# Two-layer graph network with residual norms: every second residual sum moved from TensorE to VectorE, the finishing chain run per pair of tiles, small weights and table units placed later

**Trace summary.** The page is one execution under the profiler, slowest core; times in us unless marked ns, Lnnn a source line. Parts: engine busy times, 40 slices in busy tenths (PEclk is TensorE's granted clock), DMA queues, the critical chain, the costliest instruction groups (busy, mean ns, idle before and its releaser), DMA issues.

```text
span 2701.5 us, 38105 instructions
## 1 busy us (share of the span) xinstructions
PE 2296.3 (85%) x9984; PEld 1660.2 (61%) x9984; DVE 1921.1 (71%) x4209; ACT 1658.3 (61%) x3517; POOL 1834.6 (68%) x1827
## 2 busy tenths in 40 slices
PE   8888899999999999999985777777787777777777
PEld 3467666777777777777754555555565555555543
DVE  9995766565555556555562788888888888888887
ACT  4596466666666666666645566665666656666643
POOL 1005777777777777777745777777777777777743
PEclk9998899999999999999996788877888887788888
DMA  5204457744444444445455455555454554455535
GB/s 156 85 5 154 114 151 182 241 154 161 155 161 154 161 138 158 158 154 162 150 122 164 138 140 139 140 142 145 139 139 137 143 146 139 139 139 139 143 93 161
DMA packets 177390, 387.50 MB, mean 143 GB/s; under 512 B 42285, under 2 KB 106483, under 8 KB 170658
## 3 DMA queue, kind: packets, MB, share of 16 engines
q0 software_dynamic: 83888, 233.09, 30.7%
q1 hardware_dynamic: 86242, 99.05, 12.5%
q10 hardware_dynamic: 7056, 52.99, 5.0%
HBM read 302.96 MB, written 82.03 MB: 143 GB/s over the span
## 4 chain that ended last, share of the span: by engine, by line
PE 46%; DVE 16%; POOL 16%; issue 13%; DMA 6%; DVEq 2%; ACT 1%; SPq 0%; ACTq 0%; POOLq 0%; PEldq 0%
PE ps L1676 18%; PE ps L1793 11%; PE ps L1728 9%; POOL region L1275 8%; POOL region L1320 7%; DVE nodes L883 4%; DMA region<-ha_d,idx_t 3%; PE ps L1776 3%; DMA region<-y_d,edge_z 2%; DVE region L872 2%; DVE nodes L766 2%; PE ps L1810 1%; PE ps L1645 1%; PE ps L1847 1%; PE ps L1845 1%
## 5 line engine op out<-in xcount | busy, mean ns | idle before, releaser
L1275 POOL DMA_INDIRECT region<-y_d,edge_z x856 | 877.3, 1025 | 425.7 <-issue 241.7
L1320 POOL DMA_INDIRECT region<-ha_d,idx_t x880 | 896.9, 1019 | 303.4 <-issue 245.1
L766 DVE TENSOR_TENSOR nodes<-ps,nodes 128x512 f32 x856 | 592.0, 692 | 466.6 <-PE ps L1676 332.9
L1676 PE MATMUL ps<-region 128*128 128x256 f32 x3424 | 798.1, 387 | 40.5 <-DVE nodes L766 21.1
L1676 PEld LDWEIGHTS ps<-region 128*128 128x128 f32 x3424 | 654.1, 193 | 204.5 <-issue 90.5
L1793 PE MATMUL ps<-region 128*128 128x264 f32 x1760 | 617.1, 482 | 124.5 <-DVE nodes L883 120.6
L1793 PEld LDWEIGHTS ps<-region 128*128 128x128 f32 x1760 | 356.4, 228 | 300.5 <-DVE nodes L883 219.5
L883 DVE TENSOR_TENSOR nodes<-ps,nodes 128x264 f32 x880 | 374.4, 425 | 98.3 <-DVE nodes L883 48.3
L1447 ACT ACTIVATE region<-iota_n,edge_z 128x256 f32<-128x256 f32 x856 | 365.7, 501 | 61.0 <-PE ps L1676 57.0
L1728 PE MATMUL ps<-region,edge_z 128*128 128x512 f32 x784 | 360.0, 592 | 3.8 <-ACT region L1489 2.6
L1542 ACT ACTIVATE region<-region,ones 128x512 f32<-128x512 f32 x220 | 159.2, 724 | 271.0 <-PE ps L1793 265.6
(11 more groups left out here) (261 smaller groups left out, 1862.1 us busy)
## 6 DMA issues: line engine op xcount, KB each, us to landing
ha_d<-region ACTq DMA_DIRECT2D x49, 1056.0 KB
region<-near_d SPq DMA_DIRECT2D x55, 512.0 KB, 5.4
region<-ha_d,idx_t POOLq DMA_INDIRECT x880, 3.2
region<-y_d,edge_z POOLq DMA_INDIRECT x856
edge_z<-level_d SPq DMA_DIRECT2D x55, 136.0 KB, 3.9
kl_d<-region SPq DMA_DIRECT2D x8, 903.0 KB, 14.1
edge_z<-kl_d SPq DMA_DIRECT2D x55, 129.0 KB, 2.2
y_d<-edge_z SPq DMA_DIRECT2D x25, 256.0 KB, 3.2
```

Source lines behind the costliest of these rows:

```text
L766: v.tensor_tensor(into, ps[:, u, :], into, ALU.add).then_inc(added0, 1)
L1275: g.indirect_dma_start(rows0[c % RING][:, u, :], None, y_d, bass.IndirectOffsetOnAxis(ap=y_idx[:, k:k + 1], axis=0), bounds_check=node_bou ...
L1320: g.indirect_dma_start(rows[s][:, k, :], None, ha_rows, bass.IndirectOffsetOnAxis(ap=idx_t[:, B * b + k:B * b + k + 1], axis=0), bounds_ch ...
L1676: mm = t.matmul(ps[:, u, h * D:(h + 1) * D], lhsT=sel0[c % SEL][:, u, h * P:(h + 1) * P], rhs=rows0[c % RING][:, u, :], start=True, stop=True)
```

**Old kernel.**

| | before |
|---|---|
| median (range), 3 runs | 2703.39 us (2702.83 to 2703.39) |
| profiled execution, its own time | 2703.39 us |
| its span | 2701.5 us |
| busy PE / PEld | 2296.3 / 1660.2 us |
| busy DVE / ACT / POOL | 1921.1 / 1658.3 / 1834.6 us |
| mean granted TensorE clock | 0.896 |
| 400 to 700 us: PE, DVE, POOL busy of 300 | 292.17, 180.59, 233.05 us |
| 2660 to 2680 us: PE, DVE, ACT, POOL busy of 20 | 20.00, 18.60, 11.20, 12.33 us; DMA share 0.98 |

**Task.**

```python
nb = segment_sum((x @ w1)[dst], src, N)     # first layer: gathers at dst, sums into src
x = layernorm(x + relu(x @ w0 + nb))
h_all = einsum('nf,rof->rno', x, W)                         # 8 tables of 256
s = leaky(score_src[type, src] + score_dst[type, dst])      # 8 heads
w = softmax of s over the edges of each dst (with max(.., 0) as peak)
x = layernorm(x + segment_sum(h_all[type, src] * w, dst, N)) # second layer
```

**Modification.** In the last stage, odd steps no longer go through TensorE: `add_first` adds the residual to `res` in SBUF on VectorE, and statistics and output read `res`. Even steps keep TensorE's sum, in four PSUM banks. GpSimd's `finish` runs once for every step, with operands of width 2 (it was once for two steps, of width 4), and each tile is stored by a DMA of its own as soon as it is made. In the first layer, `turn_nodes` and `table_unit` stand two groups later, the first `normalise` too, and TensorE's `small_weights` comes behind the second group of columns, not ahead of the first. A semaphore `sum_made` is added (its declaration is left out here).

```diff
@@ -317,12 +317,12 @@
         den = view(region, o, NT, H); o += NT * H
         rden = view(region, o, NT, H); o += NT * H
         res = [view(region, o + 2 * D * h, 2, D) for h in range(8)]; o += 16 * D
-        fin = [view(region, o + 2 * D * n, 2, D) for n in range(4)]; o += 8 * D
-        minus_mean = [view(region, o + 4 * n, 4) for n in range(2)]; o += 8
-        shift = [view(region, o + 4 * n, 4) for n in range(2)]; o += 8
-        moments_at = [view(region, o + 8 * n, 4, 2) for n in range(2)]; o += 16
-        veps_at = [view(region, o + 4 * n, 4) for n in range(2)]; o += 8
-        rstd_at = [view(region, o + 4 * n, 4) for n in range(2)]; o += 8
+        fin = [view(region, o + D * h, D) for h in range(8)]; o += 8 * D
+        minus_mean = [view(region, o + 2 * h, 2) for h in range(4)]; o += 8
+        shift = [view(region, o + 2 * h, 2) for h in range(4)]; o += 8
+        moments_at = [view(region, o + 4 * h, 2, 2) for h in range(4)]; o += 16
+        veps_at = [view(region, o + 2 * h, 2) for h in range(4)]; o += 8
+        rstd_at = [view(region, o + 2 * h, 2) for h in range(4)]; o += 8
 
 
 
...
@@ -412,14 +412,14 @@
 
         def turn_at(t):
 
-            return done_at(t) + (5 if t < BK - 1 else 7)
+            return done_at(t) + (7 if t < BK - 1 else 9)
 
         LATE = 25
         assert all(done_at(t) < NG for t in range(BK)) and done_at(BK - 2) == NG - 1
 
         def unit_at(t, k):
 
-            return done_at(t) + (6 if t < BK - 1 else 14) + 8 * k // 10
+            return done_at(t) + (8 if t < BK - 1 else 16) + 8 * k // 10
 
         def units_of(t):
 
...
@@ -828,7 +828,7 @@
                 for t in range(BK):
                     if g == done_at(t) + 1:
                         node_sums(t, jobs[t])
-                    if g == done_at(t) + 4:
+                    if g == done_at(t) + 6:
                         normalise(t)
 
 
...
@@ -843,6 +843,7 @@
             v.sem_inc(peaked, 2)
             v.sem_inc(added, 4)
             v.sem_inc(carry_kept, 1)
+            v.sem_inc(sum_made, 2)
 
             def mask(b):
                 v.tensor_tensor(tmask[b % 2], type_t[:, ds(B * b, B)].unsqueeze(2).to_broadcast([P, B, R]),
...
@@ -1040,30 +1041,43 @@
             v.wait_ge(rden_made, 1)
 
             def mean_values(it):
-                if it >= 8:
-                    v.wait_ge(x2_ps, it - 7)
+                if it >= 8 and it % 2 == 0:
+                    v.wait_ge(x2_ps, it // 2 - 3)
+                elif it >= 8:
+                    v.wait_ge(fin_made, 2 * it - 14)
                 v.tensor_tensor(res[it % 8].rearrange("p t (h d) -> p t h d", h=H),
                                 every[:, 2 * it:2 * it + 2, 0:D].rearrange("p t (h d) -> p t h d", h=H),
                                 rden[:, 2 * it:2 * it + 2, :].unsqueeze(3).to_broadcast([P, 2, H, HD]),
                                 ALU.mult).then_inc(res_made, 1)
 
+            def add_first(it):
+                v.wait_ge(res_made, it + 1)
+                v.wait_ge(x1_in[it % 8], 16 * (it // 8 + 1))
+                v.tensor_tensor(res[it % 8], res[it % 8], x1_back[it % 8], ALU.add).then_inc(sum_made, 1)
+
             def residual_stats(it):
-                v.wait_ge(x2_ps, it + 1)
+                par = it % 2
+                if par:
+                    v.wait_ge(sum_made, it // 2 + 3)
+                else:
+                    v.wait_ge(x2_ps, it // 2 + 1)
                 v.wait_ge(aggr_made, 2 * (ITN + it))
                 for h in range(2):
-                    v.bn_stats(stats[h][:, :], ps[:, it % 8, h * D:(h + 1) * D]).then_inc(stats_made, 1)
+                    v.bn_stats(stats[h][:, :], res[it % 8][:, h, :] if par else ps[:, it // 2 % 4, h * D:(h + 1) * D]).then_inc(stats_made, 1)
                 if it >= 4:
-                    v.wait_ge(rstd_made, ITN + 4 * (it // 2 - 2) + 4)
+                    v.wait_ge(rstd_made, ITN + 4 * (it - 4) + 4)
                 for h in range(2):
                     v.wait_ge(stats_made, 2 * (ITN + it) + h + 1)
                     v.sem_inc(stats_seen, 1)
-                    v.bn_aggr(moments_at[it // 2 % 2][:, 2 * (it % 2) + h, :], stats[h][:, :]).then_inc(aggr_made, 1)
+                    v.bn_aggr(moments_at[it % 4][:, h, :], stats[h][:, :]).then_inc(aggr_made, 1)
 
             mean_values(0)
             mean_values(1)
             for it in range(ITN):
                 if it + 2 < ITN:
                     mean_values(it + 2)
+                if it + 1 < ITN and it % 2 == 0:
+                    add_first(it + 1)
                 residual_stats(it)
 
         @block.sync
...
@@ -1238,14 +1252,17 @@
             def load_x1(it):
                 if 2 <= it < 8:
                     sp.wait_ge(b_made, 4 * NB)
+                elif it >= 8 and it % 2 == 0:
+                    sp.wait_ge(x2_ps, it // 2 - 3)
                 elif it >= 8:
-                    sp.wait_ge(x2_ps, it - 7)
+                    sp.wait_ge(sum_made, it // 2 - 1)
                 sp.dma_start(x1_back[it % 8], x1_d[ds(2 * it * P, 2 * P), :]
                              .rearrange("(t p) n -> p t n", p=P)).then_inc(x1_in[it % 8], 16)
 
             def store_out(it):
-                sp.wait_ge(fin_made, 2 * it + 2)
-                sp.dma_start(out[ds(2 * it * P, 2 * P), :].rearrange("(t p) n -> p t n", p=P), fin[it % 4]).then_inc(stored[it % 4], 16)
+                for h in range(2):
+                    sp.wait_ge(fin_made, 2 * it + h + 1)
+                    sp.dma_start(out[ds((2 * it + h) * P, P), :], fin[2 * (it % 4) + h]).then_inc(stored[it % 4], 16)
 
             for it in range(7):
                 load_x1(it)
...
@@ -1255,9 +1272,9 @@
             for it in range(ITN - 7, ITN - 1):
                 store_out(it)
             sp.wait_ge(fin_made, NT - 1)
-            sp.dma_start(out[(NT - 2) * P:N, :], fin[(ITN - 1) % 4][0:N - (NT - 2) * P, 0, :]).then_inc(stored[(ITN - 1) % 4], 16)
+            sp.dma_start(out[(NT - 2) * P:N, :], fin[2 * ((ITN - 1) % 4)][0:N - (NT - 2) * P, :]).then_inc(stored[(ITN - 1) % 4], 16)
             for n in range(4):
-                sp.wait_ge(stored[n], 16 * ((ITN + 3 - n) // 4))
+                sp.wait_ge(stored[n], 32 * ((ITN + 2 - n) // 4) + (16 if n == (ITN - 1) % 4 else 0))
 
         @block.gpsimd
         def _(g):
...
@@ -1326,23 +1343,20 @@
                 gather(b, b % 4)
 
 
-            def finish(k):
-                n, last = k % 2, min(2 * k + 1, ITN - 1)
-                some = 2 * (last - 2 * k + 1)
-                g.wait_ge(aggr_made, 2 * (ITN + last) + 2)
-                if k >= 2:
-                    g.wait_ge(fin_made, 4 * k - 4)
-                g.tensor_scalar(veps_at[n][:, 0:some], moments_at[n][:, 0:some, 1], LN_EPS, None, ALU.add).then_inc(rstd_made, 1)
-                g.tensor_scalar(minus_mean[n][:, 0:some], moments_at[n][:, 0:some, 0], -1.0, None, ALU.mult).then_inc(rstd_made, 1)
-                g.wait_ge(rstd_made, ITN + 4 * k + 1)
-                g.tensor_tensor(rstd_at[n][:, 0:some], veps_at[n][:, 0:some], minus_half[:, 0:1].to_broadcast([P, some]),
-                                ALU.pow).then_inc(rstd_made, 1)
-                g.wait_ge(rstd_made, ITN + 4 * k + 3)
-                g.tensor_tensor(shift[n][:, 0:some], minus_mean[n][:, 0:some], rstd_at[n][:, 0:some],
-                                ALU.mult).then_inc(rstd_made, 1)
-
-            for k in range((ITN + 1) // 2):
-                finish(k)
+            def finish(it):
+                n = it % 4
+                g.wait_ge(aggr_made, 2 * (ITN + it) + 2)
+                if it >= 4:
+                    g.wait_ge(fin_made, 2 * it - 6)
+                g.tensor_scalar(veps_at[n], moments_at[n][:, :, 1], LN_EPS, None, ALU.add).then_inc(rstd_made, 1)
+                g.tensor_scalar(minus_mean[n], moments_at[n][:, :, 0], -1.0, None, ALU.mult).then_inc(rstd_made, 1)
+                g.wait_ge(rstd_made, ITN + 4 * it + 1)
+                g.tensor_tensor(rstd_at[n], veps_at[n], minus_half[:, :], ALU.pow).then_inc(rstd_made, 1)
+                g.wait_ge(rstd_made, ITN + 4 * it + 3)
+                g.tensor_tensor(shift[n], minus_mean[n], rstd_at[n], ALU.mult).then_inc(rstd_made, 1)
+
+            for it in range(ITN):
+                finish(it)
 
         @block.scalar
         def _(a):
...
@@ -1567,14 +1581,13 @@
             in_batches(batch)
 
             def normalise(it):
-                n = it // 2 % 2
-                a.wait_ge(rstd_made, ITN + 4 * (it // 2) + 4)
+                par = it % 2
+                a.wait_ge(rstd_made, ITN + 4 * it + 4)
                 if it >= 4:
-                    a.wait_ge(stored[it % 4], 16 * (it // 4))
+                    a.wait_ge(stored[it % 4], 32 * (it // 4))
                 for h in range(2):
-                    at = 2 * (it % 2) + h
-                    a.activation(fin[it % 4][:, h, :], ps[:, it % 8, h * D:(h + 1) * D], ACT.Identity,
```

(15 more changed lines are left out.)

**Predicted.** In the last stage VectorE was taken as the limit, with GpSimd's chain perhaps setting the pace. Last stage +7, small weights +1, later units -1: 2703.4 + 7 + 1 - 1 = 2710.4 us, predicted 2710, range 2699 to 2719.

**After the run.** The changed kernel takes 2725.47 us (median of 4 runs, 2724.65 to 2735.58), against 2703.39 us. It is 22 us slower, above the forecast range. The profiled execution took 2729.65 us, 4.2 us above the median, so its rows are a little worse than the usual run.

What follows compares the result with a forecast made beforehand.

Steps and rivals of the forecast that it cites:

- The small weights: Start of the first sums: ScalarE holds back the third group's one-hots perhaps 8 us, mostly hidden; adds 1 us.
- the ring: Start of the first sums: five gathers in flight hide most of the perhaps 8 us that one-hots are held back.
- The shift of two groups: First layer: turning and table units two groups later keep TensorE busier when the last columns are done; takes off 1 us.
- the middle: Between start and last stage: GpSimd's gathers and TensorE are both full, so nothing moves.
- The last stage: 25 steps from about 2645 us: VectorE has 51 us of work against 43 to 46; adds 7 us.
- GpSimd's chain: Last stage: 25 runs, not 13, cost independent of width, 1.8 to 2.3 us each; may set the pace.
- The way to the other side: Stall-free gathers save 10 us, last-stage additions and chains fit in gaps: about 2696 us; chance of faster 0.16.

**Why the prediction was wrong.**

It forecast 2710 us with 2719 at most; 2725.5 us came. The direction was right, and the reason given for it was not: the forecast put nearly all of the loss into the last stage, which holds 2 us of it.

**The main cause.** The first layer's 856 gathers are issued by GpSimd one behind the other, through a ring of five groups of rows. Any stop there is kept to the end, since GpSimd has no gaps to catch up in. After the change GpSimd waited 41.8 us for TensorE to free rows, against 16.0 us, and the gathers took 1182.6 us, not 1160.7. Two parts of the change do this about equally: with only the small weights moved the kernel lost 11 us (ratio 1.0036), with only the turning, table units and normalising two groups later it lost 13 us (1.0039).

**The small weights: named, but sized at 1 us; they cost 11.** The prediction saw that they had lain in TensorE's idle time and that ScalarE would hold back the third group's one-hots, "perhaps 8 us". It then let the ring hide it. But the third group started at 261.93 us, about 18 us later than before, when TensorE ran it right behind the second one (whose start was 239.92). It was done at about 268.6 us, where it had been at about 247. With five buffers and two groups read, GpSimd could issue 28 gathers, up to 258.6 us, so the ring could hide some 11 us of delay (an estimate from these times): enough for the 8 us of the forecast, not for the 21 us that came. GpSimd stopped for 10.06 us, and once more for 5.50 us. The products lasted 11 us there (247.5 to 258.5), and then came the one-hots, 3.46 us more. With the small weights moved but ScalarE's copy put behind the one-hots of the fourth group, 5.5 us were left (ratio 1.0021, 1.0010 to 1.0031) of the 11 (1.0036, 1.0024 to 1.0048). The intervals overlap, so that both ScalarE's order and TensorE's products share the loss rests also on the traces, where the gathers took 1164.0 us instead of 1170.5. That the rest is due to the products standing between two groups of columns is argued; no run took it apart further. How much the clock adds is open. In the trace of the changed kernel the second group took 6.71 us at a granted clock of 0.52 from 240 to 245 us, that is near 1.2 GHz; it took 3.73 us when only the small weights were moved; and with the same products made once more ahead of the first group, to keep TensorE busy there, the kernel took 2712.98 us, against 2712.13 us without them, though in its trace the gathers took 2.6 us less.

**The shift of two groups: sized at -1 us; it cost 13.** The step said that TensorE would be busier behind the last columns, and that nothing moves in the middle. Both halves failed. The last column is set by its gather, so the units that moved behind it are added to the tail: 44.7 us from the last group's addition to the second layer's first gather, not 41.3. And in the middle the units met other work: with the shift alone TensorE waited 5.56 us for gathered rows and then 6.21 us for VectorE around the edge borders, ScalarE waited 8.24 us for a table store to land near the big stores of `kl_d` (the longest such wait before 500 us had been 5.41 us), and GpSimd stopped for 10.4 us between 420 and 500 us. When the edge tables' work was moved by the same two groups, these stops shrank to 0.6 us, and the loss from 13 us (ratio 1.0039) to 2.2 us (ratio 1.0014). That run moved the borders and the stores together, and took the borders away from a place where VectorE reads the next bucket numbers into registers, so it doesn't say which of these weighs most.

**The last stage: right in direction, sized at 7 us; it cost 2.** The forecast took 1.71 us a step as VectorE's own pace and added the additions on top. But that pace was TensorE's: with half of the sums gone, VectorE's step without an addition took 1.57 us, and the addition 0.6 us, so that two steps took 3.75 us, not 3.42 us. From the first multiply to the last statistics that is 47.8 us against 46.0, where the forecast had 51 us of work. The sign stood in the trace before: from 2660 to 2680 us TensorE was busy all 20.00 us and VectorE 18.60, which makes its own pace about 1.59 us of the 1.71 (an estimate from these rows). GpSimd's chain was said not to depend on its width; it does, as the power took 0.71 us at width 2 and 1.03 us at width 4, so 25 chains ran without a gap from 2673.34 to 2719.69 us, 46.4 us or 1.85 us each, at the low end of the 45 to 57 forecast. With the last stage alone changed the kernel took 2703.16 against 2701.16 us (ratio 1.0003, 0.9994 to 1.0013).

**The way to the other side**, a gain of 10 us from gathers kept free of stalls by the earlier columns and the later units, had little to win: no stop of the gathers for TensorE was over 0.3 us before, and all 55 together were 16.0 us.

**What to carry to other kernels.**

Where one engine issues transfers without gaps through a ring, compare every delay that a change puts into the consumers with what is left of the ring at that moment, not with its full depth; what goes over is never made up. Work that lies in an idle stretch costs nothing there, and its full length elsewhere, and a copy of its result in another engine's order can hold back more than the work itself. A shift of one chain against others is priced by listing, around each moved instruction, what it now meets: move all chains together, as a test, to see which part of the loss is meeting. Where two engines seem tied at one pace, compare their busy shares over the same stretch before one of them is given more work.

**What the runs showed of the hardware.**

**TensorE's clock after a wait.** A group of columns takes 3.62 us in a full stretch (2.4 GHz). With only the turning, the table units and the normalising two groups later, the group behind a wait of 6.21 us took 6.17 us. The stretches of that run (us; busy of PE, PEld, DVE, ACT, POOL; granted clock; DMA share; GB/s):

```profile
420.00:430.00 10.00, 8.54 (x39) 6.58 (x38) 8.92 (x20) 7.05 (x17) 8.17 (x7) 1.00 0.43 82
430.00:440.00 10.00, 5.24 (x13) 4.26 (x14) 5.17 (x12) 2.40 (x5) 7.27 (x8) 0.66 0.73 136
440.00:450.00 10.00, 10.00 (x44) 7.29 (x43) 4.74 (x8) 5.72 (x13) 6.97 (x7) 1.00 0.66 195
```

A long wait in a busy stage is thus paid almost one and a half times: 6.2 us idle and 2.6 us more for the next group. The shorter wait of 3.01 us at the same place in the kernel before was followed by a group of 3.75 us, at a granted clock of 1.00. The page "TensorE: Matmul & The Clock Gate" of the Trainium skill, in its section "HAM oscillation — how this bites in real kernels", tells of a matmul kernel in which each wait for a DMA makes the next tile start at the lower clock. The same trace agrees: behind a wait of 5.56 us for gathered rows the group took 6.23 us, with a mean granted clock of 0.66 from 400 to 410 us, and the wait of 6.21 us for VectorE did the same.

**GpSimd's small operations beside VectorE.** In the last stage the first operation of the chain took 0.22 us when it started in VectorE's statistics (2681.44) and 0.54 us when it started in VectorE's addition of two SBUF operands (2683.01, with the addition at 2682.79). The page "SBUF — State Buffer" of the Trainium skill, section "Who interferes with whom", says that a VectorE `tensor_tensor` with both inputs in SBUF contends with GpSimd's reads; the 0.22 against 0.54 us agree with it.
